# A two-layer graph kernel on Trainium2: the first layer's software pipeline in another order

## The chip, the cores and the metric

The kernel runs on one core of one Trainium2 chip. The metric is the device time of one execution in microseconds (us). The engines are named as in the profile: PE (matrix multiply), DVE (vector), ACT (scalar functions), POOL (general) and SP (issues transfers). Each works through its own list of instructions in order; engines meet at semaphores only.

## The reference

Two graph layers over 16 batches of 512 nodes with 128 features. The change is in the first one, a graph attention layer:

```
def _gat(h, adj, W, a, out_features):
    Wh = jnp.matmul(h, W)
    Wh1 = jnp.matmul(Wh, a[:out_features])
    Wh2 = jnp.matmul(Wh, a[out_features:])
    e = jax.nn.leaky_relu(Wh1 + jnp.swapaxes(Wh2, 1, 2), negative_slope=0.2)
    scores = jnp.where(adj > 0, e, NEG)
    return jnp.matmul(jax.nn.softmax(scores, axis=1), Wh)
h = _gat(x, adj, W1, a1, 128)          # round one
h = _gat(h, adj, W2, a2, 128)          # round two
h = _layernorm(x + h, g_ln1, b_ln1)    # norm 0
ff = jnp.matmul(jax.nn.relu(jnp.matmul(h, w_ff1) + b_ff1), w_ff2) + b_ff2
x = _layernorm(h + ff, g_ln2, b_ln2)   # norm 1
```

The second one is an attention over 8 heads with four relations, then a feed-forward with gelu. Nothing of it is changed.

## The kernel before

The first layer (`graph_layer`) runs before the attention and its feed-forward. A batch is held in four chunks of 128 nodes. The layer is a software pipeline written by hand: each engine has a function `step(t, begin, first, second, feed, more)`, and step t works on four batches at once. `begin` takes in batch t (transposes of x, codes of the adjacency, product with W1), `first` does round one of batch t-1, `second` round two and the first norm of batch t-2, `feed` the feed-forward and the second norm of batch t-3. Steps 0 to 3 are unrolled, 4 to 14 are a loop, 15 is unrolled, and `tail()` drains the pipeline and begins the attention's first products. The order of the calls in each `step` is the order in which the engine works; each call begins with its waits, and whatever follows it on that engine waits as well.

For batch t-1, round one goes so. ACT copies the score columns from the product (`xw`, `s1_own`, `s2_own`); PE spreads one of them as a row (`spread_row(0)`, L555 with a_s_own); ACT multiplies the row by the leak (`lower(0)`, L814); DVE adds and takes the minimum (`leak`, L855) and masks (`mask`, L862, with `no_edge` from `edges`, L1025); ACT takes exponentials (`exps`, L833); DVE inverts the sums (`invert`, L889) and scales rows (`scale_rows`, L896); PE multiplies (`round_one`, L593); ACT copies the result (`keep_hw`, L801). Round two does the same from `hw`: `spread_row(1)` (L555 with a_hw), `lower(1)`, `scores(1)`, `exps(1)`, `invert(1)`, then POOL scales (`scale_hw`, L1062) and PE multiplies (`round_two`, L583). `add_x` (L1038) adds the residual. Norm 0 is `norm_stats(0)` (L906, L913), `rstds(0)` on ACT (L839, L846), `norm_finish` (L920). Norm 1 is `norm_stats(1)`, `rstds(1)`, `norm_shift` (L927), `centre` on ACT (L821).

The feed-forward has `turn_h` (L506), `keep_h` on ACT (L794), `feed_up` (L567) in four chunks f, `hidden` on ACT (L827) for each, `feed_down` (L573), `add_h` on DVE (L1031), `turn_y` (L513), the second norm, `turn_n` (L519) and `keep_x` on ACT (L807). `turn_x` is L499, `turn_codes` L531 with its copy on ACT L707, `x_weights` L541. POOL's `encode` is L467 and `see` on DVE is L935.

Waits that matter: `norm_stats(1)` waits for `turn_y`; `add_x` waits for `round_two`; `turn_h` waits for `norm_finish` of the batch; `turn_codes`, behind `turn_h` on PE, fills the bank that `x_weights` uses next; `round_two` waits for `scale_hw`, and that for `invert(1)`, which waits for the four exponentials of `exps(1)`.

## Time and profile before

| what | value |
|---|---|
| median of 3 runs | 1175.76 us (1175.23 to 1180.0) |
| the profiled execution | 1180.0 us, its span 1178.2 us |
| PE busy | 1074.4 us (91%) |
| DVE busy | 933.2 us (79%) |
| ACT busy | 735.2 us (62%) |
| POOL busy | 613.2 us (52%) |
| TensorE clock granted, mean | 0.968 |

A timeline row has its start in us from the start of the span, its length in us, the engine, the line, the operation, what it writes and reads, how many instructions of the kind stand together, and in square brackets how long the engine was idle before it and what ended that. Instructions of an engine overlap a little, so from one start to the next is the better measure of what one costs. A "matmul" of fp32 data stands as two records.

### The profile page before, as it was taken

Reading aid. Unit: us, or ns where it says so; the run is one execution under the profiler, and the core shown is the slowest. Engines: PE = TensorE matmul, PEld = TensorE weight load, DVE = VectorE, ACT = ScalarE, POOL = GpSimd, SP = SyncE. Lnnn points to the kernel's source line nnn. Section 1 sums busy time; section 2 is a strip of 40 time slices with the busy share of each in tenths; the row PEclk is TensorE's granted clock in tenths of the full one; section 3 lists DMA queues with packets and bytes.
Section 4 is the critical chain, followed back from the end, with each engine's and each line's share of the span. In section 5 each row is a group of like instructions: output and inputs, shape, how many; then the busy total and the mean of one; then the engine's idle time right before and its main releaser. Section 6 shows DMA issues by size and latency. Waiting matters only on the chain. (4 is left out here: it accounts for less than half of the span.)

```text
span 1178.2 us, 21859 instructions
## 1 busy us (share of the span) xinstructions
PE 1074.4 (91%) x6087; PEld 515.6 (44%) x6087; DVE 933.2 (79%) x2324; ACT 735.2 (62%) x1341; POOL 613.2 (52%) x513
## 2 busy tenths in 40 slices
PE   3699999999988699999999999999999999889996
PEld 3666766767656223333333333333333333234442
DVE  2888888888897678888888889888888888337777
ACT  3477787777875366656666666666665665544442
POOL 3322322322212088888888888788878877700000
PEclk7699999999999799999999999999999999879998
DMA  5321131221104123322332233313331320000000
GB/s 164 112 108 54 53 106 54 66 94 53 53 32 140 36 85 109 98 65 82 112 94 77 66 112 94 87 56 115 101 93 39 116 64 2 1 5 31 36 36 36
DMA packets 49547, 86.54 MB, mean 73 GB/s; under 512 B 8920, under 2 KB 35928, under 8 KB 44379
## 3 DMA queue, kind: packets, MB, share of 16 engines
q1 hardware_dynamic: 46586, 85.59, 23.6%
q10 hardware_dynamic: 2912, 0.40, 0.2%
q8 instruction: 20, 0.33, 0.1%
q14 instruction: 29, 0.23, 0.1%
HBM read 52.12 MB, written 29.36 MB: 69 GB/s over the span
## 5 line engine op out<-in xcount | busy, mean ns | idle before, releaser
L1491 DVE TENSOR_REDUCE top<-b_peak 128x1 f32<-128x512 f32 x488 | 320.4, 685 | 75.4 <-PE b_peak L1243 73.9
L1365 ACT ACTIVATE b_prob<-b_score 128x1024 f32<-128x1024 f32 x256 | 257.9, 1026 | 157.1 <-PE b_score L1258 112.2
L1628 POOL TENSOR_TENSOR b_picked<-b_prob,mask 128x512 f32<-128x512 f32 x192 | 233.7, 1237 | 62.2 <-ACT b_prob L1365 48.6
L1628 POOL TENSOR_TENSOR b_picked<-b_prob,b_mask 128x512 f32<-128x512 f32 x192 | 235.5, 1249 | 48.7 <-ACT b_prob L1365 38.2
L467 POOL TENSOR_SCALAR a_code<-a_adj_in 128x512 bf16<-128x512 int32 x64 | 73.6, 1150 | 93.6 <-DVE a_xw_n L896 66.1
L1062 POOL TENSOR_TENSOR a_hw_n<-a_hw,a_inv 128x512 f32<-128x512 f32 x16 | 23.3, 1456 | 176.1 <-DVE a_inv L889 169.0
L833 ACT ACTIVATE a_att<-a_att,a_least 128x512 f32<-128x512 f32 x128 | 91.8, 720 | 31.3 <-DVE a_least L862 31.3
L1243 PE MATMUL b_peak<-b_k_stack,b_q_stack 96*128 96x512 bf16 x256 | 98.4, 384 | 7.1 <-DVE top L1491 6.5
L1243 PE MATMUL b_peak<-shared 96*128 96x512 bf16 x232 | 90.4, 391 | 10.0 <-issue 6.1
L862 DVE CUSTOM_DVE_ANT_0 a_att<-a_att,a_no_edge 128x512 f32<-128x512 f32 x128 | 89.5, 716 | 2.6 <-issue 2.1
L1745 ACT ACTIVATE c_hid<-c_mid,bff 128x512 f32<-128x512 f32 x64 | 44.0, 688 | 62.9 <-PE c_mid L1723 62.9
L583 PE MATMUL a_turn<-a_hw_n,a_att 128*128 128x128 f32 x512 | 62.7, 282 | 17.7 <-POOL a_hw_n L1062 17.7
L1258 PE MATMUL b_score<-shared 98*128 98x512 bf16 x256 | 77.8, 385 | 0.0
L1258 PE MATMUL b_score<-b_q_stack,b_k_stack 98*128 98x512 bf16 x256 | 76.2, 379 | 0.0
L583 PEld LDWEIGHTS a_turn<-a_hw_n,a_att 128*128 128x128 f32 x512 | 60.1, 196 | 29.9 <-issue 29.9
L1284 PE MATMUL b_o_ps<-b_picked,b_dval 128*32 128x512 f32 x512 | 68.8, 609 | 2.8 <-POOL b_picked L1628 2.7
L1243 PEld LDWEIGHTS b_peak<-b_k_stack,b_q_stack 96*128 96x128 bf16 x256 | 24.6, 96 | 102.6 <-DVE top L1491 60.8
L1284 PE MATMUL b_o_ps<-b_prob,b_val 128*32 128x512 f32 x512 | 67.1, 595 | 1.6 <-ACT b_o_t L1376 0.5
L1284 PE MATMUL b_o_ps<-b_picked,dval 128*32 128x512 f32 x512 | 68.2, 605 | 0.0
L1284 PE MATMUL b_o_ps<-b_prob,val 128*32 128x512 f32 x512 | 67.0, 595 | 1.0 <-ACT b_o_t L1376 0.3
L567 PE MATMUL a_mid<-a_h_t,wff 128*128 128x512 f32 x128 | 64.1, 606 | 3.1 <-ACT a_h_t L794 3.1
L1243 PEld LDWEIGHTS b_peak<-shared 96*128 96x128 bf16 x232 | 22.5, 97 | 95.5 <-DVE top L1491 59.7
(216 smaller groups left out, 2018.4 us busy)
## 6 DMA issues: line engine op xcount, KB each, us to landing
a_adj_in<-in_adj SPq DMA_DIRECT2D x16, 1024.0 KB, 5.3
scratch<-shared SPq DMA_DIRECT2D x32, 384.0 KB, 2.9
shared<-scratch SPq DMA_DIRECT2D x16, 768.0 KB, 6.2
scratch<-shared SPq DMA_DIRECT2D x32, 256.0 KB, 2.1
b_q_stack<-scratch SPq DMA_DIRECT2D x8, 768.0 KB, 5.4
b_k_stack<-scratch SPq DMA_DIRECT2D x8, 768.0 KB, 8.2
a_x_in<-in_x SPq DMA_DIRECT2D x16, 256.0 KB, 2.6
xs<-in_x SPq DMA_DIRECT2D x16, 256.0 KB, 5.6
```

The lines of the kernel that those rows point to most:

```text
L467: eng.tensor_scalar(code[:, c, :].rearrange("p (k q) -> p k q", k=C), adj_in[:, c, :].rearrange("p (q k) -> p k q", k=C), CODE_HI, CODE_LO ...
L567: pe.matmul(mid[f % 2][:, :], w["wff1"][0][:, f * P:(f + 1) * P], h_t[:, :], start=True, stop=True).then_inc(mid_done, 1)
L583: mm = pe.matmul(turn[:, ic * D:(ic + 1) * D], att[1][:, jc, ic * P:(ic + 1) * P], hw_n[:, jc, :], start=(jc == 0), stop=(jc == C - 1))
L833: act.activation(att[k][:, c, :], att[k][:, c, :], ACT.Exp, bias=least[k][:, c:c + 1], scale=-1.0, accum_out=total[k][:, c:c + 1]).then_in ...
L862: dve.tensor_tensor_reduce(att[k][:, c, :], att[k][:, c, :], no_edge[:, c, :], 1.0, HIGHEST, ALU.add, ALU.min, least[k][:, c:c + 1]).then_ ...
L1243: pe.matmul(peak[hh % 2][:, :], q_stack[par][0:K, h, c * P:(c + 1) * P], k_stack[par][0:K, h, :], start=True, stop=True).then_inc(sem("pea ...
L1258: mm = pe.matmul(score[u][:, k, :], k_stack[par][:, h, c * P:(c + 1) * P], q_stack[par][:, h, :], start=True, stop=True)
L1284: mm = pe.matmul(o_ps[32 * hh:32 * hh + 32, :], v[:, c, GH * g + hh, :], src[:, hh, :], start=(c == 0 and rel is None), stop=(c == C - 1 a ...
L1365: act.activation(prob[s % 2][:, 2 * u:2 * u + 2, :], score[u][:, :, :], ACT.Exp, scale=float(DH) ** -0.5).then_inc(sem("exp_ready"), 1)
L1491: dve.tensor_reduce(top[g][:, hh, c:c + 1], peak[hh % 2][:, :], AX.X, ALU.max, negate=True).then_inc(sem("peak_read"), 1)
L1628: pool.tensor_tensor(picked[(NR * s + rel) % 2][:, hh, :], prob[s % 2][:, hh, :], m, ALU.mult).then_inc(sem("picked_pool"), 1)
L1745: act.activation(hid[:, f, :], mid[f][:, :], ACT.Gelu, bias=w["bff1"][1][:, f:f + 1]).then_inc(hid_ready[f], 1)
```

## The change

It changes the order of calls in the `step` of four engines, and in few places the waits. On PE, `spread_row(1)` goes ahead of `turn_x`, `round_one` ahead of `spread_row(0)`, and `feed_down` waits once for all four chunks and then does its four matmuls together. On ACT, `lower(1)` goes ahead of the x_t copy; `lower(0)` of a batch moves into the next step; the copies of `xw` and `s1_own` move between hidden chunks 1 and 2, ahead of all exponentials; `keep_hw` goes ahead of `rstds(0)`; the copy of `s2_own` goes behind it. On DVE, `edges` goes ahead of the leaks, `invert(1)` moves behind the second mask of `scores(0)`, `see` behind `scale_rows`, `norm_shift` ahead of `add_x`. POOL's `encode` waits for `see` instead of the scaled rows. In the tail, `lower(0)` of the last batch is added, since it has left step 15.

On PE:

```diff
-            def feed_down(b, chunks=range(4), between=(0,) * 5):
-                for f in chunks:
-                    pe.wait_ge(hid_ready, FC * b + f + 1)
+            def feed_down(b, between=(0,) * 5):
+                pe.wait_ge(hid_ready, FC * b + FC)
+                for f in range(FC):
...
             def step(t, begin, first, second, feed, more):
+                if second:
+                    spread_row(1, t - 2)
                 if begin:
                     turn_x(t)
-                if second:
-                    spread_row(1, t - 2)
...
                     feed_up(t - 3, 2)
-                    feed_down(t - 3, (0,))
                     feed_up(t - 3, 3)
-                    feed_down(t - 3, (1, 2, 3))
+                    feed_down(t - 3)
...
-                if begin:
-                    spread_row(0, t)
                 if first:
                     pe.wait_ge(xw_ready, t + 1)
                     round_one(t - 1)
+                if begin:
+                    spread_row(0, t)
```

On ACT:

```diff
-                for f in range(FC):
-                    if feed:
-                        hidden(t - 3, f)
-                    if second:
-                        exps(1, t - 2, ((0,), (1,), (2, 3), ())[f])
-                if first:
-                    exps(0, t - 1, range(C))
+                if feed:
+                    hidden(t - 3, 0)
+                    hidden(t - 3, 1)
                 if begin:
                     act.wait_ge(xw_done, t + 1)
...
+                if feed:
+                    hidden(t - 3, 2)
+                if second:
+                    exps(1, t - 2, (0,))
+                if feed:
+                    hidden(t - 3, 3)
+                if second:
+                    exps(1, t - 2, (1, 2, 3))
+                if first:
+                    exps(0, t - 1, range(C))
+                if feed:
+                    rstds(1, t - 3)
+                    centre(t - 3)
+                if first:
+                    keep_hw(t - 1)
+                if second:
+                    rstds(0, t - 2)
```

On DVE, in `scores`:

```diff
                     leak(k, b, 0, s2)
+                    if k == 0:
+                        dve.wait_ge(edge_ready, b + 1)
                 for c in chunks:
                     if c + 1 < C:
+                        if c == 2:
+                            between()
                         leak(k, b, c + 1, s2)
-                    if c == 0:
-                        between()
-                        if k == 0:
-                            dve.wait_ge(edge_ready, b + 1)
                     mask(k, b, c)
```

On DVE, in `step`:

```diff
+                if first:
                     edges(t - 1)
-                    if second:
-                        invert(1, t - 2)
-
-                if first:
-                    scores(0, t - 1, s2_own, range(C), between)
+                    scores(0, t - 1, s2_own, range(C), (lambda: invert(1, t - 2)) if second else (lambda: None))
                 if feed:
                     add_h(t - 3)
                 if first:
-                    see(t - 1)
                     invert(0, t - 1)
                     scale_rows(t - 1)
+                    see(t - 1)
                 if feed:
                     norm_stats(1, t - 3)
+                    norm_shift(t - 3)
                 if second:
                     add_x(t - 2)
-                if feed:
-                    norm_shift(t - 3)
-                if second:
                     norm_stats(0, t - 2)
                     norm_finish(t - 2)
```

On POOL, ahead of `encode`:

```diff
-                        pool.wait_ge(scaled[0], t)
+                        pool.wait_ge(codes_seen, t)
```

Two places in words of the program's order follow, both from step 3, which has the order of all later ones. The first is ACT between the codes copy and the second norm. Before, a_hid (hidden, L827) and exponentials (L833) take turns, and the copies of the product come last:

```order
L707 CAST codes<-a_pair 128x2048
L827 ACTIVATE a_hid<-a_mid,bff_0 128x512
L833 ACTIVATE a_att,a_total<-a_att,a_least 128x512
L827 ACTIVATE a_hid<-a_mid,bff_0 128x512
L833 ACTIVATE a_att,a_total<-a_att,a_least 128x512
L827 ACTIVATE a_hid<-a_mid,bff_0 128x512
L833 ACTIVATE a_att,a_total<-a_att,a_least 128x512 x2
L827 ACTIVATE a_hid<-a_mid,bff_0 128x512
L833 ACTIVATE a_att,a_total<-a_att,a_least 128x512 x4
L718 COPY shared<-a_pair 128x528
```

and in the changed kernel (hidden is L835, exponentials L841, its xw copy L718):

```order
L708 CAST codes<-a_pair 128x2048
L835 ACTIVATE a_hid<-a_mid,bff_0 128x512 x2
L716 COPY a_s_own<-a_pair 128x4
L718 COPY shared<-a_pair 128x528
L835 ACTIVATE a_hid<-a_mid,bff_0 128x512
L841 ACTIVATE a_att,a_total<-a_att,a_least 128x512
L835 ACTIVATE a_hid<-a_mid,bff_0 128x512
L841 ACTIVATE a_att,a_total<-a_att,a_least 128x512 x7
L847 ACTIVATE a_lnv<-a_mv,eps 128x4
L854 ACTIVATE a_rstd<-a_lnv 128x4
```

The copies of the product stand ahead of two hidden chunks and of all exponentials, and three of the four exponentials of round two stand behind the last hidden chunk.

The second place is DVE from the leaks of round one on. Before (L855 leak, L862 mask, L1025 edges, L889 invert; the first invert here is that of round two):

```order
L855 SCALAR_TENSOR_TENSOR a_att<-a_row,a_s_own,a_low 128x512 x2
L1025 TENSOR_SCALAR a_no_edge<-codes 128x2048
L889 RECIPROCAL a_inv<-a_total 128x4
L862 ISA a_att,a_least<-a_att,a_no_edge 128x512
L862 ISA a_least 128x1
L855 SCALAR_TENSOR_TENSOR a_att<-a_row,a_s_own,a_low 128x512
```

and in the changed kernel (L863 leak, L870 mask, L1027 edges, L897 invert):

```order
L1027 TENSOR_SCALAR a_no_edge<-codes 128x2048
L863 SCALAR_TENSOR_TENSOR a_att<-a_row,a_s_own,a_low 128x512 x2
L870 ISA a_att,a_least<-a_att,a_no_edge 128x512
L870 ISA a_least 128x1
L863 SCALAR_TENSOR_TENSOR a_att<-a_row,a_s_own,a_low 128x512
L870 ISA a_att,a_least<-a_att,a_no_edge 128x512
L870 ISA a_least 128x1
L897 RECIPROCAL a_inv<-a_total 128x4
```

The inversion for round two has moved behind one mask, one leak and another mask. The two norms further down on DVE stand so in the changed kernel, the shift (L935) ahead of the addition of x (L1040):

```order
L943 TENSOR_TENSOR a_seen<-a_seen,codes 128x512
L914 BN_STATS a_stats<-a_mid 128x6 x4
L921 BN_AGGR a_mv<-a_stats 128x2 x4
L935 SCALAR_TENSOR_TENSOR a_shift<-a_mv,a_rstd 128x4
L1040 TENSOR_TENSOR a_y<-a_turn,xs 128x512
```

Before, the addition stood ahead of the shift.

## Rows read from the trace of the kernel before

**Rows 1.** Stretches: length; PE, PEld, DVE, ACT, POOL busy; PEclk, DMA, GB/s.
```profile
185.70:207.20 21.50, 19.89 (x130) 14.50 (x130) 18.73 (x57) 16.71 (x38) 5.97 (x6) 1.00 0.20 73
348.00:352.00 4.00, 1.62 (x4) 0.38 (x2) 4.00 (x10) 2.14 (x7) 0.18 (x1) 1.00 0.00 0
```

**Rows 2.** DVE timeline (start, length us, [idle before]): first leak of steps 3, 15 and of the tail.
```profile
62.58 1.41 DVE L855 SCALAR_TENSOR_TENSOR a_att<-a_row,a_hw,a_low 128x512 f32<-128x512 f32 x2 [1.52 <-PE a_row L555]
...
320.59 1.41 DVE L855 SCALAR_TENSOR_TENSOR a_att<-a_row,a_hw,a_low 128x512 f32<-128x512 f32 x2 [1.00 <-issue]
...
340.80 1.41 DVE L855 SCALAR_TENSOR_TENSOR a_att<-a_row,a_hw,a_low 128x512 f32<-128x512 f32 x2 [0.67 <-issue]
```

**Rows 3.** DVE in order of time, loop step of 191.74 us.
```profile
191.74 1.41 DVE L855 SCALAR_TENSOR_TENSOR a_att<-a_row,a_hw,a_low 128x512 f32<-128x512 f32 x2 [1.33 <-ACT a_low L814]
...
199.28 0.17 DVE L889 RECIPROCAL a_inv<-a_total 128x4 f32<-128x4 f32 x1
199.64 0.69 DVE L862 CUSTOM_DVE_ANT_0 a_att<-a_att,a_no_edge 128x512 f32<-128x512 f32 x1 [0.20 <-issue]
...
201.71 0.74 DVE L855 SCALAR_TENSOR_TENSOR a_att<-a_row,a_s_own,a_low 128x512 f32<-128x512 f32 x1
...
205.97 0.88 DVE L906 BATCH_NORM_STATS2 a_stats<-a_mid 128x6 f32<-128x128 f32 x4
...
207.37 0.69 DVE L1038 TENSOR_TENSOR a_y<-a_turn,xs 128x512 f32<-128x512 f32 x1
207.98 0.71 DVE L927 SCALAR_TENSOR_TENSOR a_shift<-a_mv,a_rstd 128x4 f32<-128x4 f32 x1
...
210.81 1.12 DVE L920 TENSOR_SCALAR a_y<-a_y,a_mv,a_rstd 128x128 f32<-128x128 f32 x4 [0.82 <-ACT a_rstd L846]
```

**Rows 4.** POOL in order of time, the same step.
```profile
199.70 1.53 POOL L1062 TENSOR_TENSOR a_hw_n<-a_hw,a_inv 128x512 f32<-128x512 f32 x1 [10.16 <-DVE a_inv L889]
```

**Rows 5.** PE in order of time, the same step and the head of the next.
```profile
201.38 3.81 PE L583 MATMUL a_turn<-a_hw_n,a_att 128*128 128x128 f32 x32 [0.89 <-POOL a_hw_n L1062]
205.02 0.60 PE L513 MATMUL a_mid<-ident,a_y_t 128*128 128x128 f32 x4
...
206.20 3.82 PE L593 MATMUL a_pair<-a_xw_n,a_att 128*128 128x130 f32 x32
...
211.35 0.60 PE L555 MATMUL a_row<-ident,a_hw 128*128 128x128 f32 x4
212.06 0.65 PE L506 MATMUL a_out<-ident,a_y 128*128 128x128 f32 x4
...
215.73 1.14 PE L541 MATMUL a_pair<-wcat,a_x_t 128*128 128x132 f32 x8
216.71 1.02 PE L567 MATMUL a_mid<-a_h_t,wff 128*128 128x512 f32 x2
```

**Rows 6.** ACT in order of time, the same step and the head of the next.
```profile
207.40 0.30 ACT L839 ACTIVATE a_lnv<-a_mv,eps 128x4 f32<-128x4 f32 x1 [0.54 <-DVE a_mv L913]
...
210.12 0.31 ACT L839 ACTIVATE a_lnv<-a_mv,eps 128x4 f32<-128x4 f32 x1
...
210.57 0.58 ACT L801 COPY a_hw<-a_pair 128x520 f32<-128x520 f32 x1
...
211.76 0.58 ACT L700 COPY a_x_t<-a_turn 128x512 f32<-128x512 f32 x1
212.22 0.61 ACT L814 ACTIVATE a_low<-a_row 128x512 f32<-128x512 f32 x1
...
213.72 1.87 ACT L707 CAST codes<-a_pair 128x2048 bf16 x1
215.48 0.69 ACT L827 ACTIVATE a_hid<-a_mid,bff 128x512 f32<-128x512 f32 x1
216.06 0.72 ACT L833 ACTIVATE a_att<-a_att,a_least 128x512 f32<-128x512 f32 x1
```

**Rows 7.** PE in order of time, step 1, at the lower clock.
```profile
27.25 2.10 PE L541 MATMUL a_pair<-wcat,a_x_t 128*128 128x132 f32 x8 [2.05 <-ACT codes L707]
```

More of the change, by code:

```diff
@@ L677, in tail @@
                     peaks(5 + 2 * f, 7 + 2 * f)
-                feed_down(B - 1, between=(13, 15, 16, 16, 16))
+                feed_down(B - 1, (13, 15, 16, 16, 16))
                 pe.wait_ge(sem_b("values0_kept"), 2)
@@ L696, in step @@
                     prep.scalar_late(act)
+                if second:
+                    lower(1, t - 2)
                 if begin:
@@ L700, in step @@
                     act.copy(x_t[:, :], turn[:, :]).then_inc(x_t_ready, 1)
-                if second:
-                    lower(1, t - 2)
+                if first:
+                    lower(0, t - 1)
                 if feed:
@@ L717, in step @@
                     both = pair[:, :, 0:2 * (D + 4)]
-                    act.copy(xw[:, t, :, :].rearrange("p (a c) d -> p a (c d)", a=2), both).then_inc(xw_ready, 1)
                     act.wait_ge(row_ready[0], t)
@@ L721, in step @@
                              both.rearrange("p a (c d) -> p a c d", c=2)[:, :, :, D + 3:D + 4]).then_inc(s1_ready, 1)
-                    lower(0, t)
+                    act.copy(xw[:, t, :, :].rearrange("p (a c) d -> p a (c d)", a=2), both).then_inc(xw_ready, 1)
+                if feed:
[13 more added lines that the diff above has]
+                    keep_hw(t - 1)
+                if second:
+                    rstds(0, t - 2)
+                if begin:
                     act.wait_ge(xw_ready, t + 1)
@@ L738, in tail @@
                 lower(1, B - 2)
+                lower(0, B - 1)
                 keep_h(B - 3)
@@ L947, in step @@
                     scores(1, t - 2, hw[:, :, D], range(C))
-                def between():
+                if first:
                     edges(t - 1)
-                    if second:
-                        invert(1, t - 2)
-                if first:
-                    scores(0, t - 1, s2_own, range(C), between)
+                    scores(0, t - 1, s2_own, range(C), (lambda: invert(1, t - 2)) if second else (lambda: None))
                 if feed:
@@ L957, in step @@
                 if first:
-                    see(t - 1)
                     invert(0, t - 1)
                     scale_rows(t - 1)
+                    see(t - 1)
                 if feed:
                     norm_stats(1, t - 3)
+                    norm_shift(t - 3)
                 if second:
                     add_x(t - 2)
-                if feed:
-                    norm_shift(t - 3)
-                if second:
                     norm_stats(0, t - 2)
```

4 lines of the change are left out of this document (removed).

## The prediction

> **What bounds the kernel now.** I read the profile from the top down. The busy time in 40 slices says that the graph layer, where every edit of the change lies, takes slices 0 to 13 or so, about a third of the span. The DVE timeline then gives the pace: in steps 3 to 14 the first leak of one step stands 21.5 us before the first leak of the next, (320.59 - 62.58) / 12 = 21.50 us, and the last step with a new batch takes 340.80 - 320.59 = 20.21 us [rows 2]. In one loop step PE is busy for 19.89 of 21.50 us, DVE for 18.73, ACT for 16.71 and POOL for 5.97 [rows 1]. No engine is full, so the pace is set by a ring of waits over several engines, and the waits must be followed one by one.
>
> The ring of before goes: first leak on DVE (191.74), DVE works nearly without a pause to the scaled rows, PE does round one (206.20), ACT copies its result (210.57), PE spreads it as a row (211.35), ACT makes the lowered row (212.22), and DVE, idle for 1.33 us and released by that lowered row, leaks again [rows 3, 5, 6]. Feed-forward work and round two stand beside this ring. Round two starts at 201.38, released by POOL's hw_n [rows 5], and the normalisations that follow it are done in time for the next step.
>
> **The change part by part.** No instruction is added or removed, apart from register work, and no transfer changes its size. All is order.
>
> Three edits shorten the old ring. On ACT the copy of hw now stands ahead of the Ln and Exp of the first norm: 210.57 - 210.12 = 0.45 us less. On PE the row of hw goes ahead of turn_x and on ACT its lowered row goes ahead of the x_t copy: 212.22 - 211.76 = 0.46 us for the copy [rows 6], and for turn_x at most the 0.65 of the like group turn_h [rows 5], of which the next group covers a part; I take 0.48. The three make 1.39 us. They are worth that only while this ring stays the longest.
>
> The other edits lengthen the way that goes through round two. On DVE the reciprocal of batch t-2 (invert 1) moves behind one mask, one leak and another mask: 201.71 - 199.64 = 2.07 us later [rows 3]. On ACT hidden 2, hidden 3 and all exponentials of the second round now stand behind the copy of xw, and the Ln and Exp of batch t-2 stand behind the copy of hw, which waits for round one. feed_down waits for all four hidden chunks. On DVE norm_shift, which waits for ACT's Exp, now stands ahead of add_x, which used to cover that wait.
>
> What closes the new ring is that stats 1 on DVE waits for turn_y, and turn_y stands behind round two on PE. Before, turn_y ended at 205.62 and DVE reached stats 1 at 205.97, so there was no wait [rows 3, 5]. With round two late, DVE waits there with all its work on the norms queued behind it. The norms feed turn_h, ahead of turn_codes on PE, and turn_codes feeds the chain on ACT that ends in invert 1. From hw_n round to hw_n, in steps from the rows:
> - POOL's hw_n to round two 201.38 - 199.70 = 1.68; round two to turn_y 205.02 - 201.38 = 3.64; turn_y 0.60 and the hand-over 0.05: 5.97 together [rows 4, 5].
> - Stats 1 to ACT's Ln 207.40 - 205.97 = 1.43; Ln to norm_shift 207.98 - 207.40 = 0.58: 2.01 [rows 3, 6].
> - norm_shift and stats 0 to ACT's second Ln 210.12 - 207.98 = 2.14, and add_x now among them, 207.98 - 207.37 = 0.61: 2.75 [rows 3, 6].
> - Second Ln to norm_finish 210.81 - 210.12 = 0.69; norm_finish 1.12 and the hand-over 0.05: 1.86 [rows 3].
> - turn_h to the codes copy 213.72 - 212.06 = 1.66; codes copy to x_weights 215.73 - 213.72 = 2.01: 3.67 [rows 5, 6].
> - x_weights to feed_up 2 216.71 - 215.73 = 0.98, that matmul 1.02, hand-over 0.10, and now hidden 2 on ACT: 2.10 [rows 5].
> - Hidden 2, one exponential, hidden 3, three exponentials: 2 x 0.58 (216.06 - 215.48) + 4 x 0.72, and 0.2 for the last accumulator read: 4.24 [rows 6].
> - Invert 1 behind the last exponential 0.05, and to hw_n 199.70 - 199.28 = 0.42: 0.47 [rows 3, 4].
>
> The sum is 5.97 + 2.01 + 2.75 + 1.86 + 3.67 + 2.10 + 4.24 + 0.47 = 23.07 us, 1.57 above 21.50. The hand-overs of 0.05 and 0.10 are estimates from the rows, where a released instruction starts 0.03 to 0.15 behind what frees it; I take 1.52 a step, with 0.9 and 2.0 as ends. The new wait for xw_done on ACT hides in this: hidden 0 and 1 end before x_weights do. DVE's own work, 18.73 us [rows 1], leaves 4.3 us of waits in 23: by the same addition about 1.3 before stats 1, and 0.6 each before norm_shift, norm_finish and the first leak. PE is free 0.98 + 2 x 0.86 = 2.70 after the start of x_weights and feed_down may go 2.10 + 0.58 + 0.72 + 0.69 + 0.12 = 4.21 after it: 1.5 idle.
>
> Loop: steps 3 to 14 are 12 periods, 12 x 1.52 = 18.2 us. Step 15: in it the old kernel won 21.50 - 20.21 = 1.29, because the next step has no turn_x and no x_t copy in the row's way; in the new order neither stands there, so that win is gone, and only some 0.3 for the register work of the loop comes back. 1.52 + 1.29 - 0.3 = 2.5 us.
>
> Start: in step 1 there is no feed-forward work, and the first exponentials stood ahead of the xw copy. They began as the codes copy ended, 0.15 or so before x_weights, which that copy released at 27.25. Now they wait for the end of x_weights, 2.10 at the low clock [rows 7], a hand-over of 0.12 and the two copies, 0.6: 3.0 later. see (0.60) used to fill DVE's wait for them and now follows the scaled rows, so the late preparation behind it on DVE is 3.6 late. In step 2 invert 1 comes behind DVE's masks, some 0.3 more. I take 3.9, with 0 (the adjacency load hides all) and 6 (TensorE stays at its low clock for one more round) as ends.
>
> Tail: feed_down of the last batch waits for its fourth hidden chunk before its first matmul, about one hidden, 0.6 us. The other two feed_downs there hide under the wait for hw_n: PE is busy for only 1.62 of 4.00 us there [rows 1]. POOL's encode starts one see later (0.60); turn_codes, which wants it, is itself later by more, and without that cover it would be the 0.60. edges ahead of its leaks costs nothing. From 0.3 to 1.5.
>
> Sum: 18.2 + 2.5 + 3.9 + 0.6 = 25.2 us. The profiled execution took 1180.0 us (span 1178.2 and 1.8 around it), so it would be 1205.2; it is 4.2 above the median of 1175.76, against which the same sum gives 1201.0.
>
> **The rivals.**
>
> The shortened ring wins (faster). If the second round's chain has slack enough, the 1.39 us come off each period: 12 x 1.39 = 16.7, or 1159 us. For it speaks that DVE waits for just that lowered row, 1.33 us in every step [rows 3]. Against it, PE waits 0.89 us for hw_n already [rows 5], so a hw_n that is 2.07 later starts round two 2.1 later, and round one stands behind that. It decides if hw_n comes under 0.7 us later than now: with 206.20 - 205.02 - 0.44 = 0.74 us of slack between turn_y (0.44 to the next) and round one [rows 5]. Chance 0.05.
>
> The ring stays half open. Only the late hw_n counts, and DVE's wait for turn_y does not pass into the next step's codes. Round one then starts at 201.38 + 2.12 (the 2.07 and the wait for the last exponential) + 3.64 + 0.44 = 207.58 instead of 206.20, 1.38 later; the way from it to the lowered row is shorter by 0.7 (row of hw at once behind turn_n, lowered row at once behind that), so 0.68 a step: 8.2 for the loop, 1.3 for step 15, 3.9 and 0.6: 14 us, 1190. Its point of decision is whether invert 1 is released by DVE's own masks or by ACT's last exponential. Chance 0.20.
>
> The two cancel within 0.5%: a late hw_n of under 1.4 us and no cost at the start, 1170 to 1181 us. Chance 0.05.
>
> The clock falls in the loop. PE would be idle in four pieces of 0.5 to 1.5 us per step. Against it, PEclk is 1.00 in the stretch in which PE was busy for only 1.62 of 4.00 us [rows 1], more idle than any stretch I expect in the new loop. If it fell to 1.2 GHz for a round in each step, the round would take twice its 3.65 us: 12 x 3.65 = 44 more, 1245 us. Chance 0.02. The Trainium skill ("TensorE: Matmul & The Clock Gate", Part 1: The HAM clock gate) says that the throttled state is the default and activity lifts it, which is what would make this rival possible; the stretch at 1.00 is the trace's answer here.
>
> **How the numbers follow.** Forecast 0.68, half open 0.20, shortened ring 0.05, cancelled 0.05, clock 0.02. The time of the likeliest is 1201 us. Its own ends are 18.2 -7/+6 for the loop and -4/+2 for the start, not all at once: 1193 to 1209. The range reaches down into the half-open case, 1188 to 1209. A measurement of this kernel can tell about 0.5%, 6 us, from no change: faster 0.05, same 0.05, slower 0.90.
>
> **What would show it.** In the profile of the changed kernel the first leaks in the loop stand 23.0 us apart. The wait before stats 1 on DVE is new, 1.2 to 1.5 us, with turn_y as what ended it; feed_down starts only after some 1.5 us idle on PE, and invert 1 follows the last exponential of the second round within 0.3 us. The 1.33 us ahead of the first leak shrink to about 0.6. If invert 1 does not touch the exponentials, or DVE does not wait for turn_y, the ring is not closed and the half-open case is right. A period under 21.5 us refutes it all; PEclk under 1.00 in the loop would show the clock.

## The result

The changed kernel takes 1195.82 us (median of 4 runs, 1195.38 to 1197.23), the kernel before beside it 1175.49 us (4 runs, 1175.14 to 1180.0). The ratio is 1.0166, with a 95% interval of 1.014 to 1.0193: 20.3 us slower, where 25.2 us were forecast. The size is known less well than this interval says. Beside the later experiments the kernel before had medians of 1180.66, 1181.12 and 1180.71 us, 5 us above the one here, and the changed kernel did not run there; set against those, its loss would be 15 us. It is slower in either case.

The step from one first leak of DVE to the next gives the pace, as in [rows 2]. DVE timeline of the changed kernel (start, length in us, engine, line, operation, tiles, idle before and what ended it): first leaks of step 3, two neighbouring loop steps, step 15 and the tail.

```profile
66.53 1.41 DVE L863 SCALAR_TENSOR_TENSOR a_att<-a_row,a_hw,a_low 128x512 f32<-128x512 f32 x2
...
201.81 1.41 DVE L863 SCALAR_TENSOR_TENSOR a_att<-a_row,a_hw,a_low 128x512 f32<-128x512 f32 x2 [0.57 <-ACT a_low L822]
...
211.47 0.17 DVE L897 RECIPROCAL a_inv<-a_total 128x4 f32<-128x4 f32 x1
211.56 0.72 DVE L863 SCALAR_TENSOR_TENSOR a_att<-a_row,a_s_own,a_low 128x512 f32<-128x512 f32 x1
212.19 1.29 DVE L870 CUSTOM_DVE_ANT_0 a_att<-a_att,a_no_edge 128x512 f32<-128x512 f32 x1
...
217.37 0.89 DVE L914 BATCH_NORM_STATS2 a_stats<-a_mid 128x6 f32<-128x128 f32 x4 [0.48 <-PE a_mid L513]
...
219.38 0.16 DVE L935 SCALAR_TENSOR_TENSOR a_shift<-a_mv,a_rstd 128x4 f32<-128x4 f32 x1 [0.60 <-ACT a_rstd L854]
...
222.50 1.12 DVE L928 TENSOR_SCALAR a_y<-a_y,a_mv,a_rstd 128x128 f32<-128x128 f32 x4 [0.72 <-ACT a_rstd L854]
224.18 1.41 DVE L863 SCALAR_TENSOR_TENSOR a_att<-a_row,a_hw,a_low 128x512 f32<-128x512 f32 x2 [0.57 <-ACT a_low L822]
...
335.72 1.41 DVE L863 SCALAR_TENSOR_TENSOR a_att<-a_row,a_hw,a_low 128x512 f32<-128x512 f32 x2 [0.25 <-issue]
...
357.46 1.41 DVE L863 SCALAR_TENSOR_TENSOR a_att<-a_row,a_hw,a_low 128x512 f32<-128x512 f32 x2
```

A loop step takes 224.18 - 201.81 = 22.37 us. Set against the first leaks of [rows 2] (62.58, 320.59, 340.80), the loss divides as follows.

| part | before | after | loss | forecast |
|---|---|---|---|---|
| start, to the first leak of step 3 | 62.58 | 66.53 | 3.95 | 3.9 |
| 12 loop periods, to step 15 | 258.01 | 269.19 | 11.18 | 18.2 |
| step 15, to the tail's first leak | 20.21 | 21.74 | 1.53 | 2.5 |
| tail, to the last batch's four peak reductions | 61.35 | 63.84 | 2.49 | 0.6 |

The rows give them so: 335.72 - 66.53 = 269.19 us for the twelve periods, 357.46 - 335.72 = 21.74 for the one behind them. The four losses make 3.95 + 11.18 + 1.53 + 2.49 = 19.2 us. The two profiled executions differ by less, 1195.46 - 1180.0 = 15.5, because the rest of the kernel took 3.8 us longer in the profiled execution of before than in that of after (774.2 against 770.5 us behind the start of the last of these reductions). No edit lies there; the mean granted clock over that rest was 0.97 before and 0.98 after.

PE timeline of the changed kernel, the step that answers to [rows 5]:

```profile
209.10 3.70 PE L573 MATMUL a_out<-a_hid,wff 128*128 128x512 f32 x8 [1.20 <-ACT a_hid L835]
213.09 3.81 PE L583 MATMUL a_turn<-a_hw_n,a_att 128*128 128x128 f32 x32 [0.29 <-POOL a_hw_n L1064]
216.73 0.60 PE L513 MATMUL a_mid<-ident,a_y_t 128*128 128x128 f32 x4
217.17 3.75 PE L593 MATMUL a_pair<-a_xw_n,a_att 128*128 128x130 f32 x32
...
221.70 0.65 PE L555 MATMUL a_row<-ident,a_hw 128*128 128x128 f32 x4
222.19 0.60 PE L499 MATMUL a_turn<-ident,a_x_in 128*128 128x128 f32 x4
223.75 0.65 PE L506 MATMUL a_out<-ident,a_y 128*128 128x128 f32 x4 [0.96 <-DVE a_y L928]
```

and POOL and ACT of the same stretch, which answer to [rows 4] and [rows 6]:

```profile
211.90 1.04 POOL L1064 TENSOR_TENSOR a_hw_n<-a_hw,a_inv 128x512 f32<-128x512 f32 x1 [12.36 <-DVE a_inv L897]
```

```profile
220.97 0.61 ACT L809 COPY a_hw<-a_pair 128x520 f32<-128x520 f32 x1
221.81 0.30 ACT L847 ACTIVATE a_lnv<-a_mv,eps 128x4 f32<-128x4 f32 x1 [0.24 <-DVE a_mv L921]
222.15 0.20 ACT L854 ACTIVATE a_rstd<-a_lnv 128x4 f32<-128x4 f32 x1
222.32 0.20 ACT L739 COPY a_s_own<-shared 128x4 f32 x1
222.49 0.78 ACT L815 ACTIVATE xs<-a_mid,columns 128x512 f32 x1
223.17 0.59 ACT L822 ACTIVATE a_low<-a_row 128x512 f32<-128x512 f32 x1
...
232.72 0.71 ACT L841 ACTIVATE a_att<-a_att,a_least 128x512 f32<-128x512 f32 x1
233.34 0.19 ACT L841 ACTIVATION_READ_ACCUMULATOR a_att<-a_att,a_least 128x1 f32 x1
```

These rows give the ring that sets 22.37 us. The reader should walk it once. First leak 201.81; DVE works through its masks without a wait and inverts at 211.47 (9.66). POOL's hw_n starts 0.43 later at 211.90, round two 1.19 later at 213.09, turn_y 3.64 later at 216.73. DVE had stood 0.48 us for it and takes the statistics at 217.37 (0.64); norm_shift follows at 219.38 (2.01), ACT's second Ln at 221.81 (2.43). Behind that Ln on ACT stand its Exp, the s2 copy and keep_x, and only then, at 223.17, the lowered row (1.36), which releases the next first leak at 224.18 (1.01). 9.66 + 0.43 + 1.19 + 3.64 + 0.64 + 2.01 + 2.43 + 1.36 + 1.01 = 22.37.

Three other chains end close behind this one: the last exponential of round two 0.31 us ahead of the inversion, feed_down 0.29 ahead of round two, and the copy of hw 0.24 ahead of the second Ln. An edit that lengthens one of them, or that shortens the ring, soon meets another bound.

### The profile page after: what moved, and what is told of

The parts are those of the page before. It is cut to its first block and busy times, and to the rows that moved or that the text cites. A ratio compares the mean times of both kernels' runs of the same rounds, so it can differ in the third digit from the quotient of the medians.

```text
span 1193.6 us, 21838 instructions
## 1 busy us (share of the span) xinstructions
PE 1070.8 (90%) x6087; PEld 514.0 (43%) x6087; DVE 936.6 (78%) x2324; ACT 735.6 (62%) x1341; POOL 604.2 (51%) x513
## 3 DMA queue, kind: packets, MB, share of 16 engines
q1 hardware_dynamic: 46586, 85.59, 23.4%
## 5 line engine op out<-in xcount | busy, mean ns | idle before, releaser
L1064 POOL TENSOR_TENSOR a_hw_n<-a_hw,a_inv 128x512 f32<-128x512 f32 x16 | 16.6, 1040 | 211.3 <-DVE a_inv L897 199.7
L841 ACT ACTIVATE a_att<-a_att,a_least 128x512 f32<-128x512 f32 x128 | 90.8, 714 | 16.0 <-DVE a_least L870 16.0
L870 DVE CUSTOM_DVE_ANT_0 a_att<-a_att,a_no_edge 128x512 f32<-128x512 f32 x128 | 94.6, 757 | 0.0
L573 PE MATMUL a_out<-a_hid,wff 128*128 128x512 f32 x128 | 59.5, 605 | 18.5 <-ACT a_hid L835 18.5
L593 PE MATMUL a_pair<-a_xw_n,a_att 128*128 128x130 f32 x512 | 62.8, 282 | 4.8 <-DVE a_xw_n L904 4.8
```

The costliest lines, as they stand in the source:

```text
L593: mm = pe.matmul(pair[:, ic // 2, at:at + D + 2], att[0][:, jc, ic * P:(ic + 1) * P], xw_n[:, jc, :], start=(jc == 0), stop=(jc == C - 1))
L841: act.activation(att[k][:, c, :], att[k][:, c, :], ACT.Exp, bias=least[k][:, c:c + 1], scale=-1.0, accum_out=total[k][:, c:c + 1]).then_in ...
L870: dve.tensor_tensor_reduce(att[k][:, c, :], att[k][:, c, :], no_edge[:, c, :], 1.0, HIGHEST, ALU.add, ALU.min, least[k][:, c:c + 1]).then_ ...
```

## The experiments

Twelve kernels ran, in three groups, with the kernel before beside each group; ratios and not absolute times are compared. "Period" is the distance of first leaks in the loop; the kernel before has 21.53 us there (21.50 is its mean with the shorter step 14). First, parts of the change were undone, alone and together. The order of ACT is called new where hidden 2 and 3 and the exponentials stand behind the copy of xw.

**Inversion back (a1).** Only the place of invert 1 is undone.

```diff
                     if c + 1 < C:
-                        if c == 2:
-                            between()
                         leak(k, b, c + 1, s2)
+                    if c == 0:
+                        between()
                     mask(k, b, c)
```

> The changed kernel with one part undone: the inversion of round two (invert 1 on DVE) stands again right behind the first two leaks of round one, ahead of the first mask. Theory A (two chains of almost one length meet at invert 1: DVE's own masks, 9.66 us after the first leak, and ACT's last exponential of round two, 9.35 us after it): the inversion can start only at about 9.4, DVE stands idle for about 1.9 us in front of it with its masks queued behind, so the period stays between 22.4 and 23.4 us against 22.4 and the kernel is 0 to 12 us slower than the changed one (1196 to 1208). Theory B (the inversion's place on DVE alone costs the period): it comes 2 us earlier, the period falls to about 21.5, 1185 us.

Measured: 1207.57 us, 1.0233 [1.021, 1.0256], period 23.50. Undoing the supposed cause made the kernel slower, as theory A has it, with a period a little above its 22.4 to 23.4. DVE timeline of this kernel:

```profile
238.83 0.18 DVE L897 RECIPROCAL a_inv<-a_total 128x4 f32<-128x4 f32 x1 [1.51 <-ACT a_att L841]
```

With ACT's new order the exponentials end late, and an early inversion stands 1.51 us for them with all masks queued behind it. The late inversion of the change lets DVE do those masks first. Beside ACT's new order and feed_down's single wait, the late place is worth 23.50 - 22.37 = 1.13 us a step.

**ACT's order back (a2), and inversion and ACT's order back (a3).** The lines of the hidden tiles and exponentials in ACT's step stand as before the change, and the copies of xw and s1 follow them; a3 has the edit of a1 too.

```diff
...
-                if feed:
-                    hidden(t - 3, 0)
-                    hidden(t - 3, 1)
+                for f in range(FC):
+                    if feed:
+                        hidden(t - 3, f)
+                    if second:
+                        exps(1, t - 2, ((0,), (1,), (2, 3), ())[f])
+                if first:
+                    exps(0, t - 1, range(C))
...
```

> The changed kernel with the old order of ACT for hidden chunks, exponentials and the copies of xw and s1 (the four hidden chunks take turns with the exponentials of round two, the copies follow all exponentials); all else as changed. Theory A: DVE still places the inversion at 9.66, and feed_down now waits for a fourth hidden chunk that comes later, so the period is 22.3 to 23.0; only the start (first leak of step 3) comes back by about 3 us, 1192 to 1200. Theory B' (ACT's order alone costs the period): 21.5 to 21.7, 1184 us.

> Both of the two before together in the changed kernel: the inversion at its old place and ACT's old order. Theory A: the inversion starts 7.5 us after the first leak as before the change, but round two stands behind feed_down, which waits for the fourth hidden chunk: feed_down ends about 12 us after the first leak, round two starts there and the period is about 22 to 23. If feed_down's single wait is harmless (rival), the period is 21.5 or less, 1180 us or less.

Measured: a2 1212.28 us, 1.0276 [1.0248, 1.0305]; a3 1210.75 us, 1.0264 [1.0236, 1.0292]. Both are slower than expected. Their periods change between two values: 23.33 and 24.53 in a2, 22.99 and 24.52 in a3. Two neighbouring steps of a2's PE timeline:

```profile
213.74 3.70 PE L573 MATMUL a_out<-a_hid,wff 128*128 128x512 f32 x8 [2.13 <-ACT a_hid L829]
...
237.07 5.40 PE L573 MATMUL a_out<-a_hid,wff 128*128 128x512 f32 x8 [2.13 <-ACT a_hid L829]
```

The wait is the same, 2.13 us, the matmuls are the same eight, and the second time they take 1.70 us more. That is the granted clock, read in the experiment on feed_down below.

**Inversion, ACT's order and feed_down back (a4), and norm_shift back too (a7).** feed_down again waits for each hidden tile by itself; a7 also puts norm_shift behind add_x.

```diff
                     feed_up(t - 3, 2)
+                    feed_down(t - 3, (0,))
                     feed_up(t - 3, 3)
-                    feed_down(t - 3)
+                    feed_down(t - 3, (1, 2, 3))
```

> As the one before and with the old feed_down (a wait for each chunk, the first chunk between feed_up 2 and 3). Theory A: all three conditions of the early round two are back: period 21.3 to 21.8, start back by 3 us, 1177 to 1184 us. If it stays at 22.4, another edit (keep_hw, norm_shift, lowered rows, POOL's wait) costs the period, and the three are acquitted.

> The changed kernel with the inversion, ACT's order, feed_down undone as in the fourth of the runs before, and norm_shift again behind add_x. That one had a period of 21.79 with DVE idle for 0.60 us before norm_shift. If that wait is what is left of the loss, the period is 21.2 to 21.4, below the kernel before (21.53), and the three shortening edits of the change (hw's row, its lowered row, keep_hw) show a gain; if it is covered elsewhere, it stays at 21.7 to 21.8.

Measured: a4 1180.13 us, 1.0003 [0.9989, 1.0016], period 21.79; a7 1179.9 us, 0.9994 [0.9976, 1.0012], period 21.67, where 21.2 to 21.4 were expected. a4 came out as its theory A has it. Within the noise of the whole time, the loss sits in three edits: the inversion, ACT's order and feed_down. What is left in the loop of a4, 21.79 - 21.53 = 0.26 us a step or 3 us in all, the medians don't show; norm_shift is worth 0.12 of it.

**feed_down alone back (a5)**, the edit of a4 on the changed kernel without the others.

> The changed kernel with the old feed_down (a wait for each chunk, the first chunk between feed_up 2 and 3), nothing else undone. Theory A: in the changed kernel feed_down ends before hw_n is there, so its start gives nothing; and the chunk in front of feed_up 3 makes hidden 3 on ACT, and with it the last exponential of round two, some 0.5 us later, more than the 0.31 us of slack before invert 1: period 22.4 to 22.8 us against 22.37. Theory B (feed_down's single wait costs the period): below 22.0 us.

Measured: 1213.73 us, 1.0273 [1.024, 1.0306]; periods of 22.53 and, for two steps of three, 24.67. PE timeline of two neighbouring steps:

```profile
222.22 3.81 PE L583 MATMUL a_turn<-a_hw_n,a_att 128*128 128x128 f32 x32 [1.92 <-POOL a_hw_n L1065]
...
244.75 5.44 PE L583 MATMUL a_turn<-a_hw_n,a_att 128*128 128x128 f32 x32 [1.92 <-POOL a_hw_n L1065]
```

Here feed_down is done early, and TensorE then stands 1.92 us in one piece before round two. In the changed kernel the same lack of work comes as 1.20 us ahead of feed_down and 0.29 ahead of round two. So feed_down's single wait, which costs a step by itself, spares the changed kernel the slower clock. Theory A's period held in the steps at full clock alone.

Steps at full clock give what the edits cost without the clock. "Old" is as before the change, "new" as in it; in all six kernels the other edits are as in the change:

| kernel | inversion | ACT's order | feed_down | step at full clock |
|---|---|---|---|---|
| a4 | old | old | old | 21.79 |
| a3 | old | old | new | 22.99 |
| a1 | old | new | new | 23.50 |
| a2 | new | old | new | 23.33 |
| a5 | new | new | old | 22.53 |
| the change | new | new | new | 22.37 |

From the changed kernel, undoing any one of the three makes the step longer; undoing all three makes it 0.58 us shorter. feed_down's single wait costs 1.20 us beside the old order of the other two (a4 to a3) and gains 0.16 beside the new one (a5 to the change). None of the three has a price of its own.

Then each of the three edits was made alone on the kernel before.

**The inversion alone (b1).**

```diff
                 for c in chunks:
+                    if c == 2:
+                        late()
                     if c + 1 < C:
...
-                    if second:
-                        invert(1, t - 2)
-
                 if first:
-                    scores(0, t - 1, s2_own, range(C), between)
+                    scores(0, t - 1, s2_own, range(C), between, (lambda: invert(1, t - 2)) if second else (lambda: None))
```

> The kernel before with one part of the change: invert 1 on DVE moved behind the second mask of round one. Theory A: the inversion starts at 9.4 us after the first leak instead of 7.54, hw_n 1.9 later, round two 1.4 to 1.9 later (POOL's hw_n may take 1.04 instead of 1.53), round one stands behind round two and turn_y and comes 0.7 to 1.3 later, and the row of hw with it: period 22.2 to 22.9 against 21.53, 8 to 17 us more in all. Rival (the place of the inversion is harmless on its own): 21.5 to 21.7.

**ACT's order alone (b6)**, the hunk on the hidden tiles and exponentials from the change; the lowered row of round one and the copy of s2_own stay behind the exponentials.

> The kernel before, where only ACT's order of hidden tiles, copy of xw and exponentials is that of the change; feed_down, the inversion and the rest stay. Theory A (the new order sends the four hidden tiles off earlier, which feeds feed_down, and the last exponential of round two later, which nothing waits for while the inversion is early... but here the inversion stands behind the first two leaks of round one, so it waits for the last exponential, some 9.35 us behind the first leak against 7.8): the ring grows by 1.0 to 1.5 us, period 22.5 to 23.0, 1193 to 1200 us (1.010 to 1.017), clock 1.00. Theory B (the earlier hidden tiles give all of it back): period 21.5, 1.00. Theory C (the later inversion opens a wait of TensorE in front of round two of 2 us or more, behind which the granted clock falls every second step): alternating 22.5 and 24.5, clock 0.97, 1205 to 1213 us.

**feed_down alone (b8)**, the hunks on feed_down from the change.

> The kernel before, where only feed_down changes: one wait for all four hidden tiles, behind the fourth feed_up, instead of one wait per tile. In the kernel before the first feed_down matmul filled part of the time before the fourth hidden tile. Theory A (feed_down's single wait makes TensorE stand in one piece in front of feed_down, and where that wait comes to about 2 us the granted clock falls behind it every second step): in the variant that lacked only ACT's order and the early inversion's undoing this cost 2.6%, so 1.02 to 1.03 (1200 to 1212 us against 1181), a period that alternates between about 22 and 24.5 us, a mean clock of 0.96 to 0.97 and a feed_down of over 5 us in every second step. Theory B (the wait only moves 0.7 us of matmul behind the fourth hidden tile): period 22.0 to 22.3, 1187 to 1192 us (1.005 to 1.009), clock 1.00 in the loop.

| kernel | us | ratio | period | longest wait of TensorE in a step |
|---|---|---|---|---|
| b1, inversion alone | 1212.36 | 1.0262 [1.0229, 1.0294] | 23.22 or 24.43 | 2.67, before round two |
| b6, ACT's order alone | 1211.16 | 1.0256 [1.0214, 1.0298] | 24.13, three times 22.92 to 23.12 | 2.29, before round two |
| b8, feed_down alone | 1209.03 | 1.0256 [1.0214, 1.0298] | 23.90, once 22.70 | 2.13, before feed_down |
| the change, all of it | 1195.82 | 1.0166 [1.014, 1.0193] | 22.37 | 1.20, before feed_down |

Each edit alone costs more than the whole change, also in steps at full clock: 23.22, 22.92 and 22.70 us against 22.37. b1 missed both of its theories: a step at full clock is longer than the 22.9 expected, the clock falls besides, and the kernel loses 31 us and not 8 to 17. b8 took the time and the slower clock of its theory A, and theory B is out; b6 those of its theory C. Both theories expected the slower clock in every second step, though, and it comes in all steps of b8 but the first and in eight of b6's twelve, so the mean clock over the loop is 0.93 and 0.95. Stretches of b8 (length; PE, PEld, DVE, ACT, POOL busy; PEclk, DMA share, GB/s), from the wait through feed_down:

```profile
234.49:236.62 2.13, 0.00 (x0) 0.00 (x1) 2.13 (x3) 2.08 (x6) 0.00 (x0) 1.00 0.00 0
236.62:239.00 2.38, 2.38 (x3) 0.97 (x4) 2.18 (x6) 0.82 (x2) 1.53 (x1) 0.57 0.00 0
239.00:241.00 2.00, 2.00 (x5) 0.87 (x4) 2.00 (x7) 1.33 (x3) 0.00 (x0) 0.66 0.00 0
```

The same in b6, before and in round two, and in the changed kernel, where the wait is 1.20 us and nothing happens to the clock:

```profile
240.65:242.94 2.29, 0.00 (x2) 0.03 (x1) 1.92 (x5) 1.07 (x4) 1.41 (x1) 1.00 0.00 0
242.94:245.00 2.06, 2.06 (x12) 2.06 (x13) 2.06 (x6) 1.16 (x3) 0.00 (x0) 0.63 0.00 0
```

```profile
207.90:209.10 1.20, 0.00 (x1) 0.01 (x1) 1.20 (x3) 1.20 (x4) 0.00 (x0) 1.00 0.00 0
209.10:212.00 2.90, 2.90 (x7) 1.43 (x8) 2.90 (x8) 2.90 (x9) 0.10 (x1) 1.00 0.00 0
```

The fall comes as the matmuls begin again, to 0.50 (so b6 reads from 244 to 246 us), that is 1.2 GHz of 2.4, and it stretches feed_down from 3.70 to 5.40 us or round two from 3.81 to 5.44. A loop step so hit is 1.2 us (a2, b1) to 2.1 us (a5) longer than one at full clock, and the next step has its wait again. Over the loop (84 to 313 us) the mean granted clock is 0.93 in b8, 0.95 in b6, 0.97 in a2 and 0.96 in a3, a5 and b1, and 1.00 in before, after, a1, a4, a7, b3, b4 and b5. The Trainium skill ("TensorE: Matmul & The Clock Gate", the section "HAM oscillation — how this bites in real kernels") describes a kernel that waits for a transfer in every round, loses the clock by it and starts each round slow. The pattern of b8 agrees; its wait, 2.13 us, is shorter than the 3 to 5 us that the Trainium skill tells of there.

**The edits that shorten (b3)**: on the kernel before, the row of hw ahead of turn_x, its lowered row ahead of x_t, keep_hw ahead of the norm's Ln and Exp.

```diff
+                if second:
+                    spread_row(1, t - 2)
                 if begin:
                     turn_x(t)
-                if second:
-                    spread_row(1, t - 2)
...
+                if second:
+                    lower(1, t - 2)
...
-                if second:
-                    lower(1, t - 2)
...
+                if first:
+                    keep_hw(t - 1)
                 if second:
                     rstds(0, t - 2)
-                if first:
-                    keep_hw(t - 1)
```

> The kernel before with the shortening edits of the change alone: PE spreads round two's row ahead of the transpose of x, ACT lowers that row ahead of its copy of x_t, and ACT keeps hw ahead of the exponent of the norm's deviations. Inversion, feed_down and ACT's exponentials as before. Theory A (the first leak's wait for ACT's lowered row is in the ring, and 0.4 us of it goes): period 21.1 to 21.3, 1173 to 1177 us (0.993 to 0.997). Theory B (keep_hw in front of the norm's Exp makes norm_finish and thereby the end of the step later by its own length, which gives it back): period 21.4 to 21.6, 1178 to 1182 us (0.998 to 1.001).

Measured: 1177.82 us, 0.9979 [0.9962, 0.9997], period 21.28 instead of 21.53. The period came out as in theory A, the time a little above it. DVE timeline of this kernel:

```profile
210.75 1.11 DVE L920 TENSOR_SCALAR a_y<-a_y,a_mv,a_rstd 128x128 f32<-128x128 f32 x4 [1.31 <-ACT a_rstd L846]
212.25 1.41 DVE L855 SCALAR_TENSOR_TENSOR a_att<-a_row,a_hw,a_low 128x512 f32<-128x512 f32 x2 [0.39 <-ACT a_low L814]
```

The wait for the lowered row falls from 1.33 [rows 3] to 0.39, but half a microsecond of it comes back one instruction earlier, where norm_finish waits 1.31 for the Exp instead of 0.82.

**The leaks ahead (b4, b5).** The wait before the first leak can be filled. In b4, on the kernel before, DVE does the first two leaks of round one ahead of those of round two, and invert 1 follows the first mask; in b5 invert 1 stays ahead of the first mask of round one, behind edges, as it stood. (The text on b5 speaks of masks of round two's end; this place is meant.)

```diff
+            def lead(b):
+                ...
+                leak(0, b, 0, s2_own)
+                leak(0, b, 1, s2_own)
...
             def step(t, begin, first, second, feed, more):
                 if second:
+                    lead(t - 1)
                     scores(1, t - 2, hw[:, :, D], range(C))
```

> The kernel before with a new order on DVE alone: the first two leaks of round one stand ahead of the first leak of round two, in the 1.33 us in which DVE waited for the lowered row of hw, and invert 1 stands behind the first mask of round one. Theory A (the ring through the first leak of round two and DVE's work behind it bounds the kernel before): two leaks, 1.32 us, leave the ring, and other waits take part of it back: period 20.6 to 21.0, kernel 6 to 12 us faster than before. Rival (round two's chain bounds it as well): 21.4 or more.

> The kernel before, where DVE does the two first leaks of round one ahead of round two's first leak, and invert 1 stays at its place in the masks of round two's end (it isn't drawn forward to the first mask). Against the variant in which both were done (0.992). Theory A (the gain came from the leaks: they fill the time in which DVE stood for ACT's lowered row at the first leak, and the inversion's place matters only by one mask's length): period 20.9 to 21.1, 1170 to 1174 us (0.990 to 0.994). Theory B (the gain came from the inversion a mask earlier): period 21.4 to 21.6, 1178 to 1182 us (0.998 to 1.001).

Measured: b4 1172.54 us, 0.992 [0.9894, 0.9947], period 20.95; b5 1170.51 us, 0.9918 [0.9895, 0.9941], period 20.79. b4 came out as expected. The gain is the leaks', as theory A of b5 has it, with a period a little below its 20.9 to 21.1; with the inversion behind the first mask the period is 20.95, ahead of it 20.79. DVE timeline of b5:

```profile
206.24 1.11 DVE L923 TENSOR_SCALAR a_y<-a_y,a_mv,a_rstd 128x128 f32<-128x128 f32 x4 [0.81 <-ACT a_rstd L846]
207.30 1.41 DVE L855 SCALAR_TENSOR_TENSOR a_att<-a_row,a_s_own,a_low 128x512 f32<-128x512 f32 x2
208.63 1.40 DVE L855 SCALAR_TENSOR_TENSOR a_att<-a_row,a_hw,a_low 128x512 f32<-128x512 f32 x2
```

The leaks of s_own, which need nothing from the late row, stand where DVE was idle for 1.33 us, and the leaks of hw begin without a wait. Both versions beat the kernel before and the changed one.

## Why the prediction came out as it did

The sign and the range held; the loss was 20.3 us and not 25.2. The loop and step 15 were put too high (by 7.0 and 1.0 us) and the tail too low (by 1.9). The path said to close the ring was the wrong one, and terms that missed in both directions offset each other, so that the total came this near is in part luck. Step by step:

- **The start** came to 3.95 us against 3.9, but not by its terms. The wait for x_weights held: the exponentials start 29.16 - 26.47 = 2.69 us behind the start of x_weights and not 0.25 ahead of it (27.00 against 27.25), 2.94 later where 3.0 was said. x_weights itself happened to start 0.78 earlier, so DVE's late preparation began 33.73 - 31.20 = 2.53 later and not 3.6. Then the preparation took 9.72 us instead of 8.17, which the forecast did not have: four of its operations ran beside POOL's encode and took some 0.8 us longer each, where two had before. One of them, in the kernel before and in the changed one:

```profile
34.28 0.47 DVE L184 TENSOR_SCALAR a_hid<-a_y,ident 3x512 f32<-3x512 bf16 x1
```

```profile
36.81 1.20 DVE L184 TENSOR_SCALAR a_hid<-a_y,ident 3x512 f32<-3x512 bf16 x1
```

Step 2 then won 0.13 instead of losing 0.3. That the sum agrees is luck. Most of the loss belongs to ACT's order: alone (b6) it moves the first leak of step 3 from 62.58 to 66.27, and with it undone (a2) the leak stands at 63.03.

- **The ring closes through turn_y**: held. DVE waits 0.48 us for it, with the norms behind it. The forecast wait was about 1.3; the difference is in the terms below. feed_down's wait was put at 1.5 and is 1.20, and norm_shift, norm_finish and the first leak wait 0.60, 0.72 and 0.57 against 0.6 each.
- **The way back to invert 1 failed.** The prediction led the ring on through turn_h, codes, x_weights, hidden tiles and the last exponential (3.67 + 2.10 + 4.24). That chain exists and ends at 233.53, but the next invert, 9.66 us behind the first leak and so at 233.84, is released by DVE's own masks 0.31 later. The ring that ends last leaves this way at the second Ln and runs over keep_x and the lowered row on ACT. This is the step that failed, and the half-open rival had it right: it named just this question as its point of decision, but its price, 0.68 a step against the 0.87 measured (0.93 as the mean of the twelve), was too low, since DVE's wait for turn_y does reach the next step, by the lowered row. (Its 1.3 for step 15 doesn't follow from its own 0.68 either: 0.68 + 1.29 - 0.3 = 1.67.)
- **The size of the ring was too large**, 23.07 against 22.37. hw_n to round two was put at 1.68 and took 1.19, because hw_n took 1.04 us and not the 1.53 of [rows 4]; norm_shift to the second Ln was put at 2.75 and took 2.43, because norm_shift took 0.16 us and not 0.71 (from its start to the next one's, 0.28 against 0.64). With all its terms as measured, the forecast ring would come to 22.1 us (22.37 less the 0.31, and 0.05 for the hand-over), which is why it isn't the one that ends last. The twelve periods cost 11.2 us instead of 18.2.
- **Step 15** was put at 2.5 and cost 1.53: the period falls from 22.37 to 21.74 there, by 0.63, where the prediction let it fall by 0.3, and the loop term in it was 1.52 and not 22.37 - 21.50 = 0.87: 0.87 + 1.29 - 0.63 = 1.53.
- **The tail** was put at 0.6 and cost 2.49, outside its 0.3 to 1.5. First, the feed_down of the batch before last was said to hide under the wait for hw_n. It does so only in part: it now waits 1.43 us for the hidden tiles (387.19), against a wait for hw_n of 0.95 before, and round two (390.73) stands 9.86 us behind the first leak of 380.87 where it stood 373.51 - 364.23 = 9.28 behind it, 0.58 later. turn_h keeps 0.51 of that. Second, what was left out altogether is the clock behind turn_h's wait. Third, the 0.6 for the last batch's feed_down held: it waits 0.34 us for the fourth hidden chunk and adds 0.51. PE timeline of the kernel before:

```profile
373.51 3.81 PE L583 MATMUL a_turn<-a_hw_n,a_att 128*128 128x128 f32 x32 [0.95 <-POOL a_hw_n L1062]
...
381.91 0.66 PE L506 MATMUL a_out<-ident,a_y 128*128 128x128 f32 x4 [1.33 <-DVE a_y L920]
...
389.47 1.02 PE L573 MATMUL a_out<-a_hid,wff 128*128 128x512 f32 x2
```

and of the changed kernel:

```profile
387.19 3.70 PE L573 MATMUL a_out<-a_hid,wff 128*128 128x512 f32 x8 [1.43 <-ACT a_hid L835]
390.73 3.73 PE L583 MATMUL a_turn<-a_hw_n,a_att 128*128 128x128 f32 x32
...
399.06 0.66 PE L506 MATMUL a_out<-ident,a_y 128*128 128x128 f32 x4 [1.34 <-DVE a_y L928]
...
400.67 1.07 PE L519 MATMUL a_mid<-ident,a_y 128*128 128x128 f32 x4
401.53 1.92 PE L567 MATMUL a_mid<-a_h_t,wff 128*128 128x512 f32 x2
...
408.52 1.13 PE L573 MATMUL a_out<-a_hid,wff 128*128 128x512 f32 x2 [0.34 <-ACT a_hid L835]
```

and the stretch's granted clock, which in the stretch that answers to it before the change (382 to 386 us) was 1.00:

```profile
400.00:403.00 3.00, 2.79 (x8) 1.45 (x8) 2.07 (x4) 2.06 (x4) 0.00 (x0) 0.63 0.00 0
```

The same matmul of L519 took 0.66 us in the kernel before. By DVE's reduction at 403.91 (before 385.57) the delay behind that first leak is 1.70, ahead of the last feed_down 1.90, behind its wait 2.41, and at the end of the reductions 2.51. The wait of turn_h alone doesn't explain the slower clock: it is 1.33 us before and 1.34 after, and before the clock held.

- **The causes named for the loss** were right as a group and wrong as a sum. The later inversion was called a lengthening of 2.07 us. Alone it is one, of 23.22 - 21.53 = 1.7 us in the steps whose clock holds, but beside the other two it gains 1.13 (a1). On one way from a4 to the change, feed_down takes the step from 21.79 to 22.99, ACT's order to 23.50, and the inversion back to 22.37; on another, by a2, feed_down takes it to 22.99, the inversion to 23.33, and ACT's order back to 22.37. So which edit is the cost depends on the order in which they are added; that the three together are it is what a4 shows.
- **The shortening edits** were put at 1.39 us while their ring is the longest; alone they gave 21.53 - 21.28 = 0.25 (b3).
- **The clock rival** was given 0.02 with one argument: that PEclk was 1.00 in a stretch with PE busy for 1.62 of 4.00 us [rows 1]. As to the changed kernel's loop the verdict is right, 1.00 throughout. The argument was not. In a5 the same wait of 1.92 us goes unpunished in one step and halves the clock in the next, so one stretch at full clock proves little about a wait that comes back in each step. The changed kernel is one undone edit away from that (a2, a5) and meets it in its own tail; the price was 1.2 to 2.1 us for a step so hit, not the 3.65 of the rival.

It stays open what decides between steps with the same wait. In the loops a wait of 1.20 us never did it, and 1.92 to 2.67 us did it in some or in nearly all steps. Length alone is not the rule: in the tail the clock fell behind 1.34 us, and a wait of 3.38 us ahead of round two at 353.00 in the kernel before, of which [rows 1] show a part, left it at 1.00. Nor is it the sum of the waits: with the same matmuls, a step of a1 takes 23.50 us and one of a5 22.53 at full clock, so TensorE idles 1 us more in a1, whose clock never fell in the loop.

## What to carry to other kernels

Edits to the order of a ring are not additive: price each one beside the others, since a late instruction may be what uses the time that another edit's lateness opens. When a wait is named as the bound, look first for work on that engine that doesn't need it, as the leaks ahead of the late row, which gave 0.8% where moving the waited-for work gave 0.2%. And look at the longest single wait of TensorE per step, not only at its sum, because in this loop two short pieces (the change) kept the clock where one piece (a5) lost it.

## What the runs showed of the hardware

The granted clock can fall in step after step of a loop whose TensorE is busy for nine tenths of the time: in b8 PEclk 0.57 and 0.66 behind a wait of 2.13 us, with TensorE busy 204.58 of 229 us over the loop. The same clock can outlast a single wait of 3.38 us, in the kernel before.

A multiplication on POOL and a mask on DVE delay each other. In [rows 3, 4] the mask (199.64) began ahead of hw_n (199.70), and took 0.69 and hw_n 1.53; in the changed kernel hw_n (211.90) began ahead of the mask (212.19), and took 1.04 and the mask 1.29. A mask of this width away from hw_n takes 0.68. The same two pairs of times come back in every loop step of these two kernels: the one that begins first takes its usual time, and the other pays 0.5 to 0.6 us. The Trainium skill ("SBUF — State Buffer", the section "Terms") calls the port pair that the two engines share an exclusive lock held for the full instruction; by that rule the one that begins first takes its usual time, which both traces bear out.
